# The second tile's first-half LayerNorm, transposes and drive products placed in the head of an SSM and ternary-FFN block on eight cores

## What was changed

LN1, the transposes and the drive of t1's first half are done in the head; two of the five groups of warming products (4 and 16) are gone. The transposes go to another bank and read from `proj`; the drive results are copied by ScalarE to `state`, where the scan later works in place. The load of t1's first half of x is issued ahead of the weights. The second drive product is issued after `up` step 4 of t0. Two waits on TensorE guard the banks.

```diff
-        WARM = (26, 18, 10, 4, 16)
+        WARM = (26, 18, 10)
+        def turn1_bank(t, h):
+            return ffn[2] if t.par and h == 0 else attn[h]
+        def drive_bank(t, h, c):
+            if t.par and h == 0:
+                return (ffn[3], attn[0])[c][:, 0:HL]
+            return (attn, down)[c][h][:, 0:HL]
...   SyncE, ahead of the first weight piece
+                    load_x(t1, 0)
                     load_w(0)
...   GpSimd
                     rstd_of_half(0, t0, h)
+                rstd_of_half(0, t1, 0)
...   TensorE, in up and head_mixes
+                        if i == 1:
+                            pe.wait_ge(drive_copied, KD * exact + 1)
+                    if k == 0:
+                        pe.wait_ge(drive_copied, KD * exact + KD)
...   TensorE, head
-                keep_warm(ffn[3], WARM[3])
+                turn(turn1_bank(t1, 0), proj, t1, 0, turn1_done, ln1_out)
                 for c in range(KD):
                     drive(t0, 1, c)
                 bias(down[0], 2)
-                keep_warm(ffn[3], WARM[4])
-                turn(t0, 0, turn2_done, ln2_out)
+                drive(t1, 0, 0)
+                turn(attn[0], normed, t0, 0, turn2_done, ln2_out)
...   TensorE, ups of t0
                     if i == SECOND_HALF:
-                        turn(t0, 1, turn2_done, ln2_out)
+                        drive(t1, 0, 1)
+                        turn(attn[1], normed, t0, 1, turn2_done, ln2_out)
...   TensorE, mixes of t0
-                            turn(t1, h, turn1_done, ln1_out)
-                        if n == DRIVE:
+                            if h:
+                                turn(turn1_bank(t1, h), normed, t1, h, turn1_done, ln1_out)
+                        if n == DRIVE and h:
...   ScalarE
+                def drive_copy(c):
+                    act.wait_ge(drive_done, KD * (half_no(t1, 0) - 1) + c + 1)
+                    act.wait_ge(state_ready, KD * (half_no(t0, 1) - 1) + c + 1)
+                    act.activation(state[:, c, 0:HL], drive_bank(t1, 0, c), ACT.Copy).then_inc(drive_copied, 1)
...
-                    for n in range(CASTS_UP):
+                    for n in range(CASTS_UP // 2):
                         cast_w(n)
+                turn1_copy(t1, 0)
+                if not exact:
+                    for n in range(CASTS_UP // 2, CASTS_UP):
+                        cast_w(n)
+                drive_copy(0)
                 turn2_hi(t0, 0)
...
                     if i == SECOND_HALF - 1:
+                        drive_copy(1)
                         turn2_hi(t0, 1)
...   VectorE
+                for j in blocks_of(0):
+                    ln1_stats(t1, j)
                 scan(t0, 0, 0)
                 scan(t0, 0, 1)
+                for j in blocks_of(0):
+                    ln1(t1, j)
                 y_stage(t0, 0)
...   the later LN1 of t1, at up steps 13 and 14
-                    for j in range(J):
+                    for j in blocks_of(1):
```

More of the change, by code:

```diff
@@ L150, in ssm_ffn_kernel @@
         drive_done = sem("drive_done")
+        drive_copied = sem("drive_copied")
         state_ready = sem("state_ready")
@@ L300, in one_pass @@
                         load_w(n)
-                    for h in range(2):
-                        load_x(t1, h)
+                    load_x(t1, 1)
                     for n in range(PIECES_H1, NWC):
@@ L375, in one_pass @@
                     for j in range(J):
-                        rstd_of(kind, t1, j)
+                        if kind or j >= J // 2:
+                            rstd_of(kind, t1, j)
                 for t in (t0, t1):
@@ L395, in product, with turn @@
                     return pe.matmul(bank, w, lo(op)[:, k, cols], start=False, stop=stop)
-                def turn(t, h, done, ready):
+                def turn(bank, src, t, h, done, ready):
                     for n, j in enumerate(blocks_of(h)):
@@ L401, in turn @@
                         for k in range(KD):
-                            mm = pe.transpose(attn[h][:, k * HL + n * P:k * HL + (n + 1) * P],
-                                              normed[:, j, k * P:(k + 1) * P], ident[:, :])
+                            mm = pe.transpose(bank[:, k * HL + n * P:k * HL + (n + 1) * P],
+                                              src[:, j, k * P:(k + 1) * P], ident[:, :])
                     mm.then_inc(done, 1)
@@ L409, in drive @@
                     for k in range(KD):
-                        mm = pe.matmul((attn, down)[c][h][:, 0:HL], bw_sb[:, 0, k, c * P:(c + 1) * P],
+                        mm = pe.matmul(drive_bank(t, h, c), bw_sb[:, 0, k, c * P:(c + 1) * P],
                                        xT[:, k, half_cols(h)], start=(k == 0), stop=(k == KD - 1))
@@ L517, in one_pass @@
                 keep_warm(down[1], WARM[1])
-                turn(t0, 0, turn1_done, ln1_out)
+                turn(attn[0], normed, t0, 0, turn1_done, ln1_out)
                 keep_warm(down[1], WARM[2])
@@ L526, in one_pass @@
                 readout(t0, 0, (0,))
-                turn(t0, 1, turn1_done, ln1_out)
+                turn(attn[1], normed, t0, 1, turn1_done, ln1_out)
                 readout(t0, 0, (1,))
                 readout(t0, 1, range(KD))
-                keep_warm(ffn[3], WARM[3])
+                turn(turn1_bank(t1, 0), proj, t1, 0, turn1_done, ln1_out)
                 for c in range(KD):
@@ L565, in one_pass @@
                         if n == TURN2:
-                            turn(t1, h, turn2_done, ln2_out)
+                            turn(attn[h], normed, t1, h, turn2_done, ln2_out)
                 if not exact:
@@ L611, in turn1_copy @@
                     act.wait_ge(turn1_done, half_no(t, h))
-                    act.activation(xT[:, :, half_cols(h)], attn[h][:, :].rearrange("p (k n) -> p k n", k=KD),
+                    if t.par and h == 0:
+                        act.wait_ge(drive_done, KD * half_no(t0, 0))
+                    act.activation(xT[:, :, half_cols(h)], turn1_bank(t, h)[:, :].rearrange("p (k n) -> p k n", k=KD),
                                    ACT.Copy).then_inc(xT_ready, 1)
@@ L689, in one_pass @@
                     for h in range(2):
-                        if n == TURN1:
+                        if n == TURN1 and h:
                             turn1_copy(t1, h)
@@ L746, in ln1 @@
                 def ln1(t, j):
-                    if t.par:
+                    if t.par and j >= J // 2:
                         dve.wait_ge(turn2_done, half_no(t0, j * 2 // J))
-                    normalise(0, t, j, normed, x_io[t.par]).then_inc(ln1_out, 1)
+                    normalise(0, t, j, proj if t.par and j < J // 2 else normed, x_io[t.par]).then_inc(ln1_out, 1)
                 def scan(t, h, c):
@@ L757, in scan @@
                         dve.wait_ge(state_ready, no - KD)
-                    dve.wait_ge(drive_done, no)
+                    if t.par and h == 0:
+                        dve.wait_ge(drive_copied, KD * exact + c + 1)
+                    else:
+                        dve.wait_ge(drive_done, no)
                     dve.tensor_tensor_scan(state[:, c, half_cols(h)], a_sb[:, c:c + 1].to_broadcast([P, HL]),
-                                           (attn, down)[c][h][:, 0:HL],
+                                           state[:, c, half_cols(h)] if t.par and h == 0 else drive_bank(t, h, c),
                                            state[:, c, HL - 1:HL] if h else 0.0,
```

## The program it belongs to

```python
# per sequence: x is 512 x 256
x = x + layernorm(attn(layernorm(x)))      # attn: u = x @ B.T; h[l] = A*h[l-1] + u[l]; h @ W.T + b
x = x + layernorm(ffn(layernorm(x)))
# ffn, ternary weights, 1024 hidden:
h = silu((x @ w1.T) * s1) * ((x @ w2.T) * s2)
h = gelu((h @ h1.T) * s_h1)                # 1024 x 1024, exact gelu
h = gelu((h @ h2.T) * s_h2)                # 1024 x 1024
out = (h @ w3.T) * s3
```

## Baseline

| | before |
|---|---|
| median time of 3 runs | 193.7 us (193.64 the lowest) |
| time of the profiled execution | 194.0 us |
| its span on the slowest core | 192.1 us (cores 190.8 to 192.1) |
| TensorE busy | 182.8 us, 95% |
| VectorE busy | 128.7 us, 67% |
| ScalarE busy | 77.8 us, 40% |
| GpSimd busy | 26.8 us, 14% |
| share of TensorE in the chain that ended last | 88% |
| granted TensorE clock, mean of each die | 0.988 and 0.991 |

### Profiler output for the unedited kernel

How to read it: one execution, slowest core, us unless ns; L and a number is a source line. 1 busy time by engine, 2 the same in 40 slices (tenths; PEclk the granted TensorE clock), 3 DMA queues, 4 the chain that set the end, 5 groups by cost and what they waited for, 6 DMA issues and landing times.

```text
span 192.1 us, 2735 instructions; the slowest of 8 cores (190.8 to 192.1 us)
## 1 busy us (share of the span) xinstructions
PE 182.8 (95%) x1010; PEld 105.5 (55%) x1010; DVE 128.7 (67%) x326; ACT 77.8 (40%) x126; POOL 26.8 (14%) x75
## 2 busy tenths in 40 slices
PE   7999979999999999999999999999999999999950
PEld 7876758565457564454444566644444444444840
DVE  2438699997399495965997544757889633242791
ACT  3117749765998141231646444712121121232200
POOL 1406250014000032700000000002110000000140
PEclk9999999999999999999999999999999999999996
DMA  5999999991000000000000000000100000000011
GB/s 164 216 324 367 334 300 367 331 346 51 0 3 0 0 0 0 5 0 0 0 0 3 0 0 0 0 3 13 41 27 27 5 0 0 0 0 0 3 60 61
DMA packets 3908, 14.67 MB, mean 76 GB/s; under 512 B 561, under 2 KB 1585, under 8 KB 2482
## 3 DMA queue, kind: packets, MB, share of 16 engines
q1 hardware_dynamic: 3888, 14.44, 23.0%
q10 hardware_dynamic: 2, 0.00, 0.0%
HBM read 13.39 MB, written 1.05 MB: 75 GB/s over the span
## 4 chain that ended last, share of the span: by engine, by line
PE 88%; DVE 7%; POOL 2%; issue 1%; POOLq 0%; DVEq 0%
PE ffn L395 31%; PE ffn L394 31%; PE down L505 3%; DVE stats L721 2%; PE attn L402 2%; PE attn L394 2%; PE attn L410 2%; PE down L422 2%; PE down L395 2%; PE attn L395 2%; PE down L394 2%; PE down L496 2%; PE down L495 2%; PE down L410 1%; POOL rstd L348 1%
## 5 line engine op out<-in xcount | busy, mean ns | idle before, releaser
L395 PE MATMUL ffn<-h_op,w_f 128*128 128x512 f16 x224 | 85.0, 380 | 0.0
L394 PE MATMUL ffn<-h_op,w_f 128*128 128x512 f16 x224 | 85.0, 379 | 0.0
L654 ACT ACTIVATE full<-ffn,mix_scale 128x512 f32<-128x512 f32 x28 | 19.2, 687 | 70.7 <-PE ffn L395 70.7
L831 DVE TENSOR_SCALAR h_op<-full 128x512 f16<-128x512 f32 x32 | 13.6, 425 | 35.5 <-ACT full L654 35.2
L395 PEld LDWEIGHTS ffn<-h_op,w_f 128*128 128x128 f16 x224 | 21.9, 98 | 26.1
L394 PEld LDWEIGHTS ffn<-h_op,w_f 128*128 128x128 f16 x224 | 21.9, 98 | 26.0
L738 DVE SCALAR_TENSOR_TENSOR h_op<-full,h_op 128x512 f16<-128x512 f32 (+1 forms) x56 | 34.2, 610 | 1.3
L345 POOL TENSOR_TENSOR var_plus<-mean_var,eps 128x1 f32<-128x1 f32 x28 | 6.1, 216 | 152.1 <-DVE mean_var L723 151.8
L395 PE MATMUL ffn<-x_op,w_f 128*128 128x256 f16 (+1 forms) x96 | 26.4, 308 | 0.0
L394 PE MATMUL ffn<-x_op,w_f 128*128 128x256 f16 (+1 forms) x96 | 26.4, 308 | 0.0
L803 DVE SCALAR_TENSOR_TENSOR full<-ffn,gate_scale,full 128x256 f32<-128x256 f32 (+1 forms) x24 | 13.5, 564 | 8.9 <-ACT full L630 8.8
(11 more groups left out here) (94 smaller groups left out, 203.6 us busy)
## 6 DMA issues: line engine op xcount, KB each, us to landing
w_f<-w_dram SPq DMA_DIRECT2D x5, 1024.0 KB, 27.3
h_op<-w_dram SPq DMA_DIRECT2D x4, 1024.0 KB, 12.9
w_spare<-w_dram SPq DMA_DIRECT2D x2, 1024.0 KB, 19.7
x_io<-x_dram SPq DMA_DIRECT2D x4, 256.0 KB, 12.4
out_dram<-x_io SPq DMA_DIRECT2D x8, 128.0 KB, 1.7
bw_sb<-bw_dram SPq DMA_DIRECT2D x2, 256.0 KB, 5.0
rows_sb<-rows_dram SPq DMA_DIRECT2D x1, 256.0 KB, 15.3
cols_sb<-cols_dram SPq DMA_DIRECT2D x1, 17.0 KB, 4.4
```

Of the source, the lines that this page charges most:

```text
L394: pe.matmul(bank, w, hi(op)[:, k, cols], start=start, stop=False)
L395: return pe.matmul(bank, w, lo(op)[:, k, cols], start=False, stop=stop)
L654: act.activation(full[n % UNIT_BUFS][:, :], mix_bank(t, n)[:, :], ACT.Gelu, scale=mix_scale[:, layer, c:c + 1]).then_inc(gelu_done, 1)
L831: dve.tensor_scalar(hi(op)[part], full[n % UNIT_BUFS][:, :], 2.0 ** power, None, ALU.mult).then_inc(g_hi, 1)
```

## Measured

Faster: a run takes 1.0% less time than it did.

| | before | after |
|---|---|---|
| median time | 193.75 us (4 runs) | 191.71 us (4 runs, 191.69 to 191.91) |
| ratio, 95% interval | | 0.9896 [0.9881, 0.9911] |
| profiled execution, span of its slowest core | 194.0, 192.1 us | 191.91, 190.1 us |
| mean granted clock of the dies | 0.988, 0.991 | 0.990, 0.994 |

The kernel is 2.04 us faster (193.75 - 191.71). The other three before took 193.64 to 193.81 us. The page after has these engine lines: busy time, share of the span, instructions.

The account below looks back on a forecast made before the run. TensorE has no gap between t0's mixes, so time taken out there comes off the end: -2.15 + 0.1 + 0.2 = about -1.85 us, giving 191.8 us, range 191.0 to 192.8 us.

Parts of the forecast that it names:

- Main cause: TensorE's gapless list between t0's mixes: four of eight transposes and two of four drive products leave, 0.43 + 1.72 = 2.15 us.
- The head took the work for almost nothing: TensorE's head: first drive product replaces 16 warming products, transposes replace 4; counted +0.1 us, as a small wait follows.
- The second drive product was hidden: In the head, it falls in TensorE's 0.98 us wait for VectorE's LN2 before the last transposes and should cost nothing.
- The extra copy on ScalarE: Ahead of the high part of t0's second half, some 0.4 us; +0.2 us of new wait for TensorE at up step 8.
- VectorE's room in the head: 2.04 us idle ahead of VectorE's first scan, enough for two blocks' statistics; normalisations, some 0.7 us, fit before the first readout.
- The way to the other side: t1's x lands late behind B and W loads; t0's first scan waits, head moves 2.5 to 3 us, about 194.4 us.
- Fewer warming products did not move the clock: TensorE's head: fewer warming products should not move the clock, since real products take their place.

## Afterwards

### Why the prediction was right, and where its terms were off

The forecast was 191.8 us, within 2% of before; the kernel took 191.71 us against 193.75 us, a ratio of 0.9896 [0.9881, 0.9911]. Timed a second time it had a ratio of 0.9922 [0.9905, 0.9938], or 192.2 us, also within the forecast range.

**Main cause.** The change takes four transposes and two float32 drive products out of TensorE's list between the mixes, where that engine never waits. The distance from the first mix product behind the head to the second tile's first readout fell from 14.69 to 12.53 us, that is by 2.16 us; the prediction had 2.15. With the same work done there a second time, and the head left as changed, the distance was 14.69 us again and the ratio to before was 1.003 [1.0018, 1.0042]: the whole gain was gone. The drive products are dear for their size: two of 256 columns in float32 took 0.86 us in the chain, 0.43 us each, while float16 products of 256 columns follow each other at 0.11 us. By the Trainium skill, FP8 and Floating Point Precision, section TensorE Precision Notes, a true FP32 product takes 4 passes through the array; the trace agrees, with 0.43 against 0.11 us.

**The head took the work for almost nothing, as forecast.** The prediction let the first drive product (0.86 us) stand for 16 warming products and the transposes for 4, and counted +0.1 us. The median core's first up product moved from 20.59 to 20.82 us (to 20.70 us in a second trace), the latest from 21.59 to 21.60 us. That the room was the filler's was shown by running both: with the warming products put back beside the real work, the first up product came 0.8 us later on cores with the same start.

**The second drive product was hidden, as forecast.** From the first up product to the restart of the ups behind LN2's transposes it is 6.39 us before (21.59 to 27.98) and 6.38 us after (20.86 to 27.24); these are start times in TensorE's timelines.

**The extra copy on ScalarE was undersized: +0.2 us forecast, +0.30 us measured.** The copy holds back the high part of the first tile's second half, so VectorE's low part starts 0.17 us after it could. TensorE loses 0.17 us at up step 8 and another 0.13 us ahead of the head's first mix product. In the timeline VectorE runs without a gap from there through the ups and carries its delay along. With the copy alone left out the distance to that mix product was 12.67 us in place of 12.97 us on six of eight cores. The prediction followed the delay to its first waiter and stopped there.

**One term was missing: -0.14 us.** Two of the four later LN1 blocks of the second tile left VectorE's list at up steps 13 and 14. Before, a gate product of VectorE (`full`) stood behind them. ScalarE waited 1.10 us for it, so its next items, the casts of the weights for the last two of the eight 128-row blocks of the head's mixes, began late. Such a cast takes 1.04 us, so the first of the two ended at 47.12 us on core 0, and TensorE's product that needs it began at 47.27 us, 0.14 us later than it could have followed the one before. After, ScalarE waited 0.25 us there, and nothing held TensorE. Timelines of ScalarE, core 0 before, then core 6 after:

```profile
45.76 0.42 ACT L638 ACTIVATE h_op<-full 128x256 f16<-128x256 f32 x1 [1.10 <-DVE full L803]
46.08 1.99 ACT L600 ACTIVATE w_f<-w_spare 128x1024 f16<-128x1024 f32 x2
...
45.22 0.42 ACT L666 ACTIVATE h_op<-full 128x256 f16<-128x256 f32 x1 [0.25 <-DVE full L840]
45.54 1.99 ACT L619 ACTIVATE w_f<-w_spare 128x1024 f16<-128x1024 f32 x2
```

In the chain the product adds 0.34 us where it otherwise adds 0.22. First before, then after (start, time added):

```profile
48.29 0.34 PE attn L394
...
47.84 0.22 PE attn L406
```

This term is read from the traces; it was not run alone. It is not the copy's 0.30 us given back, as the distance from the head's first mix product to the first one behind the head stayed at 17.3 us with the copy left out. The two errors nearly cancel: -2.16 + 0.30 - 0.14 = -2.00 us, against -1.85 forecast and -2.04 measured. That the forecast total came within 0.1 us is in part luck: beside these two errors, the head moved by +0.01 us on its latest core and +0.23 us on the median one, against +0.1 forecast, and the repeated timing gave 0.5 us less gain.

**VectorE's room in the head was read from an unusual core.** The prediction took 2.04 us of idle time ahead of the first scan as room for the statistics of two blocks. That was the profiled core, where four drive instructions took 2.02 us; on the others they took 1.1 to 1.2 us, and the idle time was 0.26 to 1.35 us. Core 0 of the kernel before had this much room:

```profile
10.83 0.69 DVE L759 TENSOR_TENSOR_SCAN state<-cols_sb,attn 128x256 f32<-128x256 f32 x1 [1.13 <-PE attn L410]
```

The statistics need 1.08 us (9.94 to 11.02 us on core 0 after). There they just fit. Where the first tile's x comes late, they do not, as on core 7 after, where the scan follows them without a gap and the first up product comes at 21.27 us:

```profile
10.44 0.42 DVE L755 BATCH_NORM_STATS2 stats<-x_io 128x6 f32<-128x256 f32 x1
...
11.52 0.68 DVE L796 TENSOR_TENSOR_SCAN state<-cols_sb,attn 128x256 f32<-128x256 f32 x1
```

**The way to the other side was real, and priced too low.** The prediction said that a late x would hold the scan and move the head by 2.5 to 3 us, giving 194.4 us. With that load issued one weight piece later, the ratio was 1.0142 [1.0092, 1.0193], 196.5 us at 193.75. On five cores the data alone moved the first up product by 2.4 us, as priced. On three cores TensorE, idle for the wait, came back at half clock, and it moved by 4.2 us or more; on the slowest of them the statistics had also waited 4.37 us for the data, against 2.3 to 3.0 us on the others. In the kernel as changed the load stands ahead of the weights, and this did not happen.

**Fewer warming products did not move the clock, for the reason given: real products took their place.** In the kernel after, the eight readouts ahead of the ups took 1.94 or 1.95 us on every core, in both of its traces, at a granted clock of 1.00. With the warming products taken out of the kernel before and nothing put in, they took 2.94 to 3.40 us on three cores, the granted clock fell to 0.50 there, and the ratio was 1.0033 [1.0014, 1.0052]. By the Trainium skill, TensorE: Matmul & The Clock Gate, Part 1, activity releases the throttle and idleness restores it, with 1.2 and 2.4 GHz as the two states; the windows agree, with 1.00 and 0.50 of the full clock.

What stays open is the spread of the cores. The same kernel gave 0.9896 and, timed again, 0.9922. Waits of ScalarE for the first weight pieces, up to 1.4 us on one core of the second trace, and late x are seen on single cores. With the same order of loads and the second drive copy left out, the statistics of the second tile's x waited up to 1.26 us on one core. How much of them comes from the 256 KB now ahead of the weights was not isolated. The latest head, before and after, belongs to a core whose first drive product took 2.02 us in place of 1.1, without a fall of the granted clock in the record; why is not known. The stretch from the start of VectorE's last instruction to the end, 4.0 to 5.2 us, also differs from core to core.

### What to carry to other kernels

Filler products that keep the clock up mark room for real work of the same length. Take that work from a stretch where the engine never waits, and the gain is its time in the chain there, here 2.16 us. Read the room for it on every core, not only on the profiled one, and put its input ahead of the bulk loads. Follow a delay on a helper engine that runs without gaps to the end of the stage: here the first waiter paid 0.17 us and a later one 0.13.

### What the runs showed of the hardware that was not expected

- Taking out some 1.1 us of filler, with waits of 0.6 to 0.7 us in its place, put TensorE to the granted clock 0.50 on three of eight cores in the execution traced, while five cores with the same program kept 1.00. The loss was 1 to 1.5 us on those cores, and the slowest core sets the time.
- A wait of 4.16 us for data cost more than its length: TensorE ran the next six readout instructions in 2.77 us in place of 1.46. Waits of 2.02 and 3.28 us on two other cores of that execution were followed by the granted clock 0.50 too, while after waits of 2.28 to 2.77 us five cores kept 1.00.
- The Trainium skill, TensorE: Matmul & The Clock Gate, Part 1, states a peak-current limit of 13/16 of the clock once three cores of a die run dense matmuls. The runs here differ: with eight cores busy and TensorE at 95%, the mean granted clock was 0.988 to 0.996 in the profiled execution of the kernel after, and 1.00 on every core from 2 to 180 us.
